# Reading a transposed block in another order, eight spare products, and maxima turned as whole tiles

## The chip, the cores and the metric

One core of a Trainium2 chip runs the kernel. The metric is the device time of one execution in microseconds, lower is better. TensorE (PE) multiplies and turns matrices, VectorE (DVE), ScalarE (ACT) and GpSimd (POOL) work on rows, and SyncE (SP) issues most of the transfers. Each engine runs its own list of instructions in order; semaphores join them.

## What the reference computes

Four blocks in a row act on x, of 2 batches, 512 tokens and 128 features, under a condition of 32 numbers per batch:

- An adapter whose two 128 x 128 weights depend on the condition: `dWd = ((h @ Wdd.T + bdd) * 0.1).reshape(B, 128, 128)`, the same for `dWu`, then `x + relu(x @ (Wd + dWd).T + bd) @ (Wu + dWu).T + bu`. Wdd and Wdu have 16384 rows of 32 numbers each, 2 MB apiece.
- Attention of 16 heads of 8 features after a conditioned norm, with a softmax over 512 keys, followed by a gated feed-forward layer of width 512.
- A feed-forward layer with a conditioned norm, a GELU gate, activations rounded to 8 bits and weights rounded to -1, 0 and 1.
- A layer norm with a conditioned shift.

```python
dWd = ((h_lang @ Wdd.T + bdd) * DELTA_SCALE).reshape(B, BN, D)
dWu = ((h_lang @ Wdu.T + bdu) * DELTA_SCALE).reshape(B, D, BN)
...
attn = jax.nn.softmax(scale * jnp.einsum('bnqd,bnkd->bnqk', q, k), axis=-1)
```

## The kernel before

**The opening.** SP loads Wdd (w = 0) and then Wdu (w = 1) in four pieces each (k = 0 to 3, 512 KB a piece) into `hyper`. VectorE turns each piece in blocks of 32 x 32 (`turn`, L1407 to L1410) into `hyperT`, in which each partition holds 32 rows q of 32 numbers; the four partition blocks hold four different sets of rows, which `cond_block` (the condition, set in four blocks on a diagonal) keeps apart. TensorE multiplies a piece in `hyper_product(w, k)` (L543 to L551): for each j of 4 it takes the numbers x*4 + j of all 32 rows, 8 x 32 = 256 columns, with `cond_block` as the stationary operand, into the 32 partitions of column tile j. So the four products of a j run side by side in the array. Float32 products take two instructions each, hence eight per piece. The result goes to a PSUM bank that two pieces share, laid out as 8 rows x of 64 numbers q.

ScalarE copies the products out (`hyper_out`, L1084 to L1089), TensorE turns them (`hyper_transpose`, L554 to L561), and VectorE adds them to the weights (`delta`, L1434). The order of TensorE's work in the opening is written out by hand at L602 to L623: products (0,0) and (0,1), the turns of four small weights (`transpose_small`, L518 to L524, which wait for loads issued by POOL), products (0,2) and (0,3), the conditioned columns (L526 to L532), product (1,0), the turns of w = 0, products (1,1) and (1,2), the turns of Wd and Wu with their biases (`transpose_l0`), product (1,3), the turns of x of batch 0 (`transpose_x`), and the turns of w = 1. From there follow the adapter (`l0_down`, `l0_up`), the turns of q, k, v, o and of the gate weight (`first_weight`, L595 to L600), and the first norm. The end of the last product also frees SP's next loads (L323 to L328: gate, hidden and both up weights) and POOL's memsets at L396 and L397, since these reuse the memory.

**The attention.** Two heads form a pair; there are 16 pairs. `Qst` and `Kst` hold queries and keys in rows of 64 partitions per head, split into high and low parts. For each pair and each of four tiles of 128 queries, `scores_for_max` (L717, products at L736) computes the scores and VectorE takes the row maximum (`row_max`, L1514). POOL splits the eight maxima of a row and pair into a rounded high and a low part (`split_max`, L412 to L420). Then the maxima must lie across the partitions as two rows per head of `Qst`, so that the second score product (`scores_for_exp`, L748) subtracts them. For the pairs below `ACROSS` = 4, `transpose_max` (L751 to L762) makes one product per tile of queries and head: the stationary operand is two columns (high and low), the moving one the unit matrix, and the result is two rows, 128 columns, at partition 32 or 96. ScalarE copies these rows into `Qst` (`max_out`, L1198 to L1206). For the other pairs a single turn and a transfer issued by SP do it. ScalarE takes the exponentials (L1293), and `values` (L768, L778) multiplies them with the values, four heads in four column tiles with contiguous columns.

What goes through the three PSUM banks of a ring (score tiles for the exponential, maxima, turned weights and others) has a fixed order, the list `TURNS`; the places of the maxima in it are set by `OPENING` and `AHEAD_OF` (L65 to L72), and TensorE's calls at L888 to L970 follow it by hand.

Of the kernel before, what the change touches and what calls it, by code (L numbers as in the profile page):

```python
# [7 lines left out]
ALU = mybir.AluOpType  # L8
# [3 lines left out]
F32R = mybir.dt.float32r  # L12
# [4 lines left out]
P = 128  # L17
B = 2
L = 512
D = 128  # L20
NT = L // P
H = 16
DH = D // H
C = 32
# [4 lines left out]
PARTS = 2  # L29
PAIRS = B * H // 2  # L30
PB_PAIRS = H // 2
SEP = 64
BLOCK = 2 * PARTS * DH
# [12 lines left out]
QP = D // PIECES  # L46
# [26 lines left out]
ACROSS = 4  # L73
# [14 lines left out]
def build(nc, x, cond, Wd, bd, Wu, bu, Wdd, bdd, Wdu, bdu, agw, abw, Wq, Wk, Wv, Wo, aaw, fgw, fbw,  # L88
          gate_w, hidden_w, out_w, out_b, faw, norm_w, up_w, down_w, ln_w, ln_b, lin_w, lin_b, out):
    with ExitStack() as ctx:  # L90
        def sb(name, shape, dt=F32):
            return ctx.enter_context(nc.sbuf_tensor(name, shape, dt))

        def sem(name):
            return ctx.enter_context(nc.semaphore(name))


        bank = [ctx.enter_context(nc.psum_tensor(f"bank{i}", [P, 1024 if i in (0, 2) else 512], F32))
                for i in (0, 2, 4, 5, 6, 7)]
        S_BUF = [bank[0], bank[1]]  # L100
        bank = [bank[0][:, 0:512], bank[0][:, 512:1024], bank[1][:, 0:512], bank[1][:, 512:1024],
                bank[2][:, :], bank[3][:, :], bank[4][:, :], bank[5][:, :]]
# [3 lines left out]
        def l0_bank(b, t):  # L106
# [5 lines left out]
        ident = sb("ident", [P, P])  # L112
# [8 lines left out]
        hyper = sb("hyper", [P, 2, D * C])  # L121
# [3 lines left out]
        cond_block = sb("cond_block", [P, C])  # L125
# [23 lines left out]
        maxes = sb("maxes", [P, 2, 2, NT])  # L149
        max_split = sb("max_split", [P, 2, 2, PARTS, NT])  # L150
# [21 lines left out]
        hyperT = spare[:, :].rearrange("p (w q r) -> p w q r", w=2, r=C)  # L172
# [10 lines left out]
        silu_s = hyper[:, 1, 0:1024].rearrange("p (r l) -> p r l", r=2)  # L183
        gelu_s = hyper[:, 1, 1024:2048].rearrange("p (r l) -> p r l", r=2)
        qk_full = hyper[:, 1, 2048:3072].rearrange("p (o l) -> p o l", o=2)
        parts_1 = hyper[:, 1, 0:2048].rearrange("p (o i l) -> p o i l", o=2, i=PARTS)
        downT = xnorm[:, :, :, :].rearrange("p b t d -> p b (t d)")
        o_tok = spare[:, 0:1024].rearrange("p (b t d) -> p b t d", b=B, t=NT)
# [10 lines left out]


        names = """constants_set ld_cond ld_x0 ld_x1 ld_ws0 ld_ws1 ld_l0 ld_qkvo ld_bd ld_bu ld_gh ld_out ld_up ld_down qk_lo m_evac ln_y0 ln_y1 ln_scaled
            ld_rows ident_set ident_ready  ones_ready identb_ready v_ones vst_zero w_sq_done
            rows_ready tanh_in tanh_done shift_steps shift_ready 
            down_steps down_q_ready s_maxed m_hi m_split ring_filled ring_done q_first k_first pv_done v_staged
            v_evac cond_tr x_tr ws_evac ws_tr crep_ready rows_mm hyper_turned hyper_mm hyper_out first_weight_tr first_weight_out
# [7 lines left out]
        S = {n: sem(n) for n in names}  # L213
# [14 lines left out]
        def hyper_bank(w, k):  # L228
            return (bank[k // 2], (bank[2], bank[2], bank[3], bank[5])[k])[w]
# [25 lines left out]
        def ring_bank(key):  # L255
            return RING_BANK[TURN[key] % RING]

        def ring_free(pe, key):
            if TURN[key] >= RING:
                pe.wait_ge(S["ring_done"], TURN[key] - RING + 1)  # L260
# [97 lines left out]
        def _(pool):  # L358
# [35 lines left out]
            fill_stacks(LAID, FILLED)  # L394
            pool.wait_ge(S["hyper_mm"], 2 * PIECES)
            pool.memset(Vaug[:, :, :, :, DH:DH + 1], 1.0).then_inc(S["v_ones"], 1)  # L396
            pool.memset(Vst[:, :, :, :, :], 0.0).then_inc(S["vst_zero"], 1)  # L397
            pool.wait_ge(S["vst_zero"], 1)

# [11 lines left out]

            def split_max(pair):  # L412
                slot = pair % 2
                mx, part = maxes[:, slot], max_split[:, slot]
                pool.wait_ge(S["s_maxed"], 4 * pair + 4)
                if pair >= 2:
                    pool.wait_ge(S["ring_filled"], TURN["max", pair - 2] + 1)
                pool.tensor_copy(part[:, :, 0, :].bitcast(F32R), mx).then_inc(S["m_hi"], 1)  # L418
                pool.wait_ge(S["m_hi"], pair + 1)
                pool.tensor_tensor(part[:, :, 1, :], mx, part[:, :, 0, :], ALU.subtract).then_inc(S["m_split"], 1)  # L420

            def stage_values(g, kcs=range(NT)):
                for kc in kcs:
# [24 lines left out]
            stage_values(0)  # L448
            split_second(1)
            split_max(2)  # L450
            split_max(3)
            for g in range(1, G):
# [52 lines left out]
        def _(pe):  # L505
# [12 lines left out]
            def transpose_small(half):  # L518
                pe.wait_ge(S[f"ld_ws{half}"], 16 * 4)
                if half:  # L520
                    pe.wait_ge(S["qkvo_evac"], 4)
                for n in range(4):
                    last = pe.transpose(bank[(7, 6)[half]][0:C, n * P:(n + 1) * P], small_w[:, 4 * half + n, :], ident[:, :])  # L523
                last.then_inc(S["ws_tr"], 1)  # L524
# [18 lines left out]
            def hyper_product(w, k):  # L543
                pe.wait_ge(S["hyper_turned"], PIECES * w + k + 1)
                pe.wait_ge(S["block_ready"], PB)
                turned = hyperT[:, w, QP * k:QP * (k + 1), :].rearrange("p q (x j) -> p j x q", j=4)
                rows_out = hyper_bank(w, k).rearrange("p (x q) -> p x q", q=2 * QP)
                for j in range(4):
                    last = pe.matmul(rows_out[C * j:C * (j + 1), :, QP * (k % 2):QP * (k % 2 + 1)], cond_block[:, :],  # L549
                                     turned[:, j], start=True, stop=True, tile_position=(0, C * j), skip_group_check=True)  # L550
                last.then_inc(S["hyper_mm"], 1)  # L551

# [42 lines left out]
            def first_weight():  # L595
# [3 lines left out]
                    last = pe.transpose(bank[7][:, m * P:(m + 1) * P], gate_hidden[:, 0, m, :], ident[:, :])  # L599
                last.then_inc(S["first_weight_tr"], 1)  # L600

            hyper_product(0, 0)  # L602
            hyper_product(0, 1)
            transpose_small(0)
            hyper_product(0, 2)
            hyper_product(0, 3)
            condition_columns(0)
            hyper_product(1, 0)
# [142 lines left out]
            def transpose_max(pair):  # L751
                key = "max", pair
                ring_free(pe, key)
                pe.wait_ge(S["m_split"], pair + 1)
                if pair < ACROSS:
                    for t in range(NT):
                        for i in range(2):
                            at = SEP * i + BLOCK
                            last = pe.matmul(ring_bank(key)[at:at + PARTS, t * P:(t + 1) * P], max_split[:, pair % 2, i, :, t],  # L759
                                             ident[:, :], start=True, stop=True, tile_position=(0, at), skip_group_check=True)  # L760
                    last.then_inc(S["ring_filled"], 1)
                    return  # L762
                pe.transpose(ring_bank(key)[0:2 * PARTS * NT, 0:P],  # L763
                             max_split[:, pair % 2].rearrange("p j i n -> p (j i n)"), ident[:, :]
                             ).then_inc(S["ring_filled"], 1)
# [317 lines left out]
        def _(act):  # L1083
            def hyper_out(w, ks):  # L1084
                act.wait_ge(S["hyper_mm"], PIECES * w + ks[-1] + 1)
                at, end = QP * (ks[0] % 2), QP * (ks[-1] % 2 + 1)
                src = hyper_bank(w, ks[0]).rearrange("p (x q) -> p x q", q=2 * QP)[:, :, at:end]
                half = 2 * QP * (ks[0] // 2)
                act.activation(hyper_rows[w][:, :, half + at:half + end], src, ACT.Copy).then_inc(S["hyper_out"], 1)  # L1089

# [680 lines left out]
```

## Time and profile before

| | us |
|---|---|
| median of 3 runs | 194.69 (194.47 to 194.88) |
| the profiled execution | 194.86 |
| its span, from the first to the last instruction | 193.1 |
| TensorE busy | 175.0 (91%) |
| VectorE busy | 146.1 (76%) |
| ScalarE busy | 135.7 (70%) |
| GpSimd busy | 56.3 (29%) |

All times in the views are microseconds from the start of the span, unless they are marked ns. A row of a timeline gives start, length, engine, line, operation, output and inputs, number of instructions, and in brackets the idle time before and what ended it. Instructions that follow one another at the same line are merged into one row. PEld is TensorE's weight load, which runs beside its products. A product's row lasts from its issue to its end, so rows of products that follow one another overlap.

### The profile page before, as it was taken

What the parts mean: (1) busy time and instruction counts of PE and PEld (TensorE: products, weight loads), DVE (VectorE), ACT (ScalarE), POOL (GpSimd) and SP (SyncE); (2) the same over time, 40 slices, a digit from 0 to 9 for tenths busy, and PEclk for the clock granted to TensorE, in tenths of its full rate; (3) what the DMA queues carried; (4) which work ended last, traced back from release to release, by engine and by line L of the source; (5) the groups of instructions that cost most, each with busy time, mean ns of one, the idle gap of its engine ahead of it and who ended that gap; (6) DMA issues with size and microseconds to landing.
All of it is one profiled execution on the core that took longest, in us unless ns stands there. A gap on an engine that the chain in (4) does not pass through costs nothing.

```text
span 193.1 us, 3654 instructions
## 1 busy us (share of the span) xinstructions
PE 175.0 (91%) x1201; PEld 85.2 (44%) x1201; DVE 146.1 (76%) x278; ACT 135.7 (70%) x304; POOL 56.3 (29%) x153
## 2 busy tenths in 40 slices
PE   0599989999999999999999999999999999999840
PEld 0043566453533345344333434445455846655420
DVE  2784566996666999898999989588846632599984
ACT  3031585889788678898889988776765458598890
POOL 8998200085410111111112111531102040012661
PEclk9999999999999999999999999999999999999995
DMA  5999725894999000000000000000000000000002
GB/s 169 362 392 333 148 107 160 277 238 118 290 274 217 14 3 2 4 2 3 5 2 2 5 0 1 8 2 0 5 0 0 0 3 0 0 0 0 5 2 109
DMA packets 7821, 15.74 MB, mean 82 GB/s; under 512 B 1210, under 2 KB 3194, under 8 KB 7546
## 3 DMA queue, kind: packets, MB, share of 16 engines
q1 hardware_dynamic: 7536, 15.37, 26.6%
q8 instruction: 10, 0.16, 0.4%
q0 software_dynamic: 256, 0.13, 0.3%
q14 instruction: 9, 0.07, 0.1%
q10 hardware_dynamic: 10, 0.00, 0.0%
HBM read 10.68 MB, written 4.72 MB: 80 GB/s over the span
## 4 chain that ended last, share of the span: by engine, by line
PE 79%; ACT 6%; DVE 6%; DMA 3%; issue 2%; POOL 1%; DVEq 0%; POOLq 0%; ACTq 0%
PE bank L778 17%; PE bank L748 15%; PE bank L736 8%; PE bank L1011 7%; PE bank L860 5%; PE bank L549 4%; DMA small_w<-in_L_cond_ffn_beta_w 3%; PE bank L985 3%; PE bank L759 2%; PE bank L660 1%; PE bank L638 1%; DVE maxes L1514 1%; ACT spare L1149 1%; PE bank L763 1%; PE bank L703 1%
## 5 line engine op out<-in xcount | busy, mean ns | idle before, releaser
L1514 DVE TENSOR_REDUCE maxes<-bank 128x2 f32<-128x1024 f32 x64 | 77.1, 1223 | 10.4 <-PE bank L736 10.0
L1293 ACT ACTIVATE probs<-bank 128x512 f32<-128x512 f32 x128 | 68.7, 600 | 13.8 <-PE bank L748 10.7
L748 PE MATMUL bank<-Qst,Kst 64*128 64x512 f32 x128 | 44.0, 465 | 0.0
L736 PE MATMUL bank<-Kst,Qst 64*128 64x512 f32 x128 | 39.7, 451 | 0.5 <-DVE maxes L1514 0.3
L778 PE MATMUL bank<-probs,Vst 128*32 128x256 f32 (+1 forms) x408 | 38.1, 445 | 0.0
L748 PEld LDWEIGHTS bank<-Qst,Kst 64*128 64x128 f32 x128 | 19.0, 183 | 25.2 <-ACT probs L1293 16.2
L418 POOL CAST max_split<-maxes 128x8 fp32r<-128x8 f32 x16 | 3.0, 190 | 73.3 <-DVE maxes L1514 73.3
L736 PEld LDWEIGHTS bank<-Kst,Qst 64*128 64x128 f32 x128 | 16.0, 184 | 5.8 <-DVE maxes L1514 4.8
L1011 PE MATMUL bank<-up_T,hT 128*128 128x512 f32 x32 | 14.9, 599 | 0.0
L860 PE MATMUL bank<-hT,gate_hiddenT 128*128 128x512 f32 x32 | 14.9, 599 | 0.0
L778 PEld LDWEIGHTS bank<-probs,Vst 128*32 128x32 f32 x408 | 8.0, 108 | 15.6 <-ACT probs L1293 8.2
L549 PE MATMUL bank<-spare,cond_block 128*32 128x256 f32 x64 | 9.8, 710 | 3.9 <-DVE spare L1409 3.9
L1409 DVE STREAM_TRANSPOSE spare<-hyper 128x1024 f32<-128x1024 f32 x8 | 9.8, 1240 | 2.6 <-DMA hyper<-in_L_cond_Wdd 2.2
L1559 DVE TENSOR_TENSOR spare<-bank,hyper 128x512 f32<-128x512 f32 x8 | 5.4, 687 | 5.1 <-PE bank L860 2.8
L471 POOL TENSOR_TENSOR spare<-x_tok,out_bias 128x512 f32<-128x512 f32 x2 | 3.0, 1525 | 18.8 <-DVE x_tok L1552 18.8
L985 PE MATMUL bank<-out_T,spare 128*128 128x128 f32 x64 | 8.2, 278 | 0.3 <-DVE spare L1559 0.2
L860 PEld LDWEIGHTS bank<-hT,gate_hiddenT 128*128 128x128 f32 x32 | 5.6, 190 | 5.8 <-issue 4.8
L985 PEld LDWEIGHTS bank<-out_T,spare 128*128 128x128 f32 x64 | 7.6, 192 | 1.1 <-issue 0.5
L492 POOL TENSOR_SCALAR deq<-absmax,absw 128x1 f32<-128x1 f32 x8 | 2.3, 290 | 18.9 <-DVE absmax L1585 18.9
L1011 PEld LDWEIGHTS bank<-up_T,hT 128*128 128x128 f32 x32 | 5.6, 190 | 4.8 <-issue 4.8
L428 POOL COPY Vst<-spare 128x36 f32<-128x36 f32 x32 | 5.9, 219 | 5.6 <-PE bank L778 5.6
L1101 ACT ACTIVATE small_wT<-bank 32x512 f32<-32x512 f32 x2 | 1.2, 591 | 8.2 <-PE bank L523 8.2
(209 smaller groups left out, 268.3 us busy)
## 6 DMA issues: line engine op xcount, KB each, us to landing
hyper<-in_L_cond_Wdd SPq DMA_DIRECT2D x4, 512.0 KB, 5.7
hyper<-in_L_cond_Wdu SPq DMA_DIRECT2D x4, 512.0 KB, 9.3
kept_rows<-Qst SPq DMA_DIRECT2D x8, 256.0 KB, 3.7
kept_rows<-hyper SPq DMA_DIRECT2D x8, 256.0 KB, 3.2
Qst<-kept_rows SPq DMA_DIRECT2D x2, 512.0 KB, 8.3
Kst<-kept_rows SPq DMA_DIRECT2D x2, 512.0 KB, 9.1
Qst<-kept_rows SPq DMA_DIRECT2D x2, 320.0 KB, 4.4
Kst<-kept_rows SPq DMA_DIRECT2D x2, 320.0 KB, 6.1
```

The costliest lines, as they stand in the source:

```text
L428: pool.tensor_copy(Vst[:, g % BG, kc, :, at:at + DH + 1], Vaug[:, g, kc, :, :]).then_inc(S["v_staged"], 1)
L549: last = pe.matmul(rows_out[C * j:C * (j + 1), :, QP * (k % 2):QP * (k % 2 + 1)], cond_block[:, :], turned[:, j], start=True, stop=True, t ...
L736: mm = pe.matmul(S_BUF[n % 2][:, i * L:(i + 1) * L], Qst[at:at + SEP, pair, t * P:(t + 1) * P], Kst[at:at + SEP, pair, :], start=True, sto ...
L748: pe.matmul(ring_bank(key), Kst[at:at + SEP, pair, c * P:(c + 1) * P], Qst[at:at + SEP, pair, :], start=True, stop=True).then_inc(S["ring_ ...
L778: mm = pe.matmul(OT_BANK[VW * j:VW * (j + 1), at:end], Vst[:, g % BG, c, j, :], probs[:, c % 2, j, at:end], start=g % BG == 0 and c == 0 a ...
L860: pe.matmul(PAIRS[n % 2][s], gate_hiddenT[:, s, m * P:(m + 1) * P], hT[:, b, :], start=True, stop=True).then_inc(S[("gate_mm", "hidden_mm" ...
L985: return pe.matmul(bank[1 + t % 3][:, 0:D], actT[:, b, m, t * P:(t + 1) * P], out_T[:, b, m, :], start=m == 0, stop=m == M - 1)
L1011: pe.matmul(PAIRS[n % 2][s], hT[:, b, t * P:(t + 1) * P], up_T[:, s, :], start=True, stop=True).then_inc(S[signal], 1)
L1293: act.activation(probs[:, c % 2, j, :], ring_bank(("e", g, c, j)), ACT.Exp, scale=ATTN_SCALE).then_inc(S["ring_done"], 1)
L1409: dve.transpose(hyperT[:, w, QP * k:QP * (k + 1), :].rearrange("p q r -> p (q r)"), hyper[:, w, QP * C * k:QP * C * (k + 1)]).then_inc(S[" ...
L1514: dve.tensor_reduce(maxes[:, pair % 2, :, t], S_BUF[n % 2][:, :].rearrange("p (q k) -> p q k", k=L), AX_X, ALU.max).then_inc(S["s_maxed"], 1)
L1559: dve.tensor_tensor(actT[:, b, m, :], (bank[0], bank[6])[n % 2], silu_s[:, n % 2, :], ALU.mult).then_inc(S["act_done"], 1)
```

## The change

It has three parts.

- `hyper_product` reads the same 256 columns of a j in another order: the inner loop goes over the 8 numbers x, which are 16 bytes apart, and the outer one over the 32 rows q, 128 bytes apart. Before, the inner loop went over q and the outer one over x. The product is written as one contiguous half of the bank, laid out (q x), and `hyper_out` reads it back from PSUM with x outside and q inside, in steps of 8 numbers, so that what it writes is laid out as before.
- Eight spare products of the unit matrix with itself (128 columns, two instructions each) are put into TensorE's opening: six ahead of (0,0), one ahead of (0,1), one ahead of (0,3). They write to a bank that is used later, and nothing reads them.
- For pairs 0 to 3 the split maxima go to columns 32, 33, 96 and 97 of a tile of 128 columns per tile of queries, `max_wide`, that POOL has set to zero before, and TensorE turns four whole tiles per pair. The result in the ring bank has the same rows at the same partitions.

```diff
@@ -183,6 +183,7 @@
+        max_wide = hyper[:, 0, 2048:2048 + 2 * NT * P].rearrange("p (s t m) -> p s t m", s=2, t=NT)
@@ -394,6 +395,7 @@
             pool.memset(Vaug[:, :, :, :, DH:DH + 1], 1.0).then_inc(S["v_ones"], 1)
+            pool.memset(hyper[:, 0, 2048:2048 + 2 * NT * P], 0.0).then_inc(S["wide_zero"], 1)
             pool.memset(Vst[:, :, :, :, :], 0.0).then_inc(S["vst_zero"], 1)
@@ -411,13 +413,19 @@
             def split_max(pair):
                 slot = pair % 2
-                mx, part = maxes[:, slot], max_split[:, slot]
+                mx = maxes[:, slot]
                 pool.wait_ge(S["s_maxed"], 4 * pair + 4)
                 if pair >= 2:
                     pool.wait_ge(S["ring_filled"], TURN["max", pair - 2] + 1)
-                pool.tensor_copy(part[:, :, 0, :].bitcast(F32R), mx).then_inc(S["m_hi"], 1)
+                if pair < ACROSS:
+                    pool.wait_ge(S["wide_zero"], 1)
+                    rows_of = max_wide[:, slot].rearrange("p t (i m) -> p i t m", i=2)
+                    high, low = rows_of[:, :, :, BLOCK], rows_of[:, :, :, BLOCK + 1]
+                else:
+                    high, low = max_split[:, slot, :, 0, :], max_split[:, slot, :, 1, :]
+                pool.tensor_copy(high.bitcast(F32R), mx).then_inc(S["m_hi"], 1)
                 pool.wait_ge(S["m_hi"], pair + 1)
-                pool.tensor_tensor(part[:, :, 1, :], mx, part[:, :, 0, :], ALU.subtract).then_inc(S["m_split"], 1)
+                pool.tensor_tensor(low, mx, high, ALU.subtract).then_inc(S["m_split"], 1)
@@ -543,10 +551,10 @@
-                turned = hyperT[:, w, QP * k:QP * (k + 1), :].rearrange("p q (x j) -> p j x q", j=4)
-                rows_out = hyper_bank(w, k).rearrange("p (x q) -> p x q", q=2 * QP)
+                turned = hyperT[:, w, QP * k:QP * (k + 1), :].rearrange("p q (x j) -> p j q x", j=4)
+                at, end = L // 2 * (k % 2), L // 2 * (k % 2 + 1)
                 for j in range(4):
-                    last = pe.matmul(rows_out[C * j:C * (j + 1), :, QP * (k % 2):QP * (k % 2 + 1)], cond_block[:, :],
+                    last = pe.matmul(hyper_bank(w, k)[C * j:C * (j + 1), at:end], cond_block[:, :],
                                      turned[:, j], start=True, stop=True, tile_position=(0, C * j), skip_group_check=True)
@@ -599,10 +607,17 @@
+            def spare_products(n):
+                for _ in range(n):
+                    pe.matmul(bank[4][:, 0:P], ident[:, :], ident[:, :], start=True, stop=True)
+
+            spare_products(6)
             hyper_product(0, 0)
+            spare_products(1)
             hyper_product(0, 1)
             transpose_small(0)
             hyper_product(0, 2)
+            spare_products(1)
             hyper_product(0, 3)
@@ -754,10 +769,7 @@
                     for t in range(NT):
-                        for i in range(2):
-                            at = SEP * i + BLOCK
-                            last = pe.matmul(ring_bank(key)[at:at + PARTS, t * P:(t + 1) * P], max_split[:, pair % 2, i, :, t],
-                                             ident[:, :], start=True, stop=True, tile_position=(0, at), skip_group_check=True)
+                        last = pe.transpose(ring_bank(key)[:, t * P:(t + 1) * P], max_wide[:, pair % 2, t, :], ident[:, :])
@@ -1084,7 +1096,7 @@
-                src = hyper_bank(w, ks[0]).rearrange("p (x q) -> p x q", q=2 * QP)[:, :, at:end]
+                src = hyper_bank(w, ks[0]).rearrange("p (q x) -> p x q", q=2 * QP)[:, :, at:end]
```

## Rows read from the trace of the kernel before

**Rows 1.** The page's chain of waits, share of the span by engine.

```profile
PE 79%; ACT 6%; DVE 6%; DMA 3%; issue 2%; POOL 1%; DVEq 0%; POOLq 0%; ACTq 0%
```

**Rows 2.** The chain of waits in order of time, opening: start, length, what.

```profile
3.60 6.28 DMA small_w<-in_L_cond_ffn_beta_w
...
10.96 2.19 PE bank L549 x13
...
14.13 1.24 PE bank L549 x8
...
16.39 2.30 PE bank L549 x12
```

**Rows 3.** Timeline of TensorE, the first products and two turns of small weights.

```profile
6.29 2.54 PE L549 MATMUL bank<-spare,cond_block 128*32 128x256 f32 x16 [3.91 <-DVE spare L1409]
9.92 1.04 PE L523 MATMUL bank<-ident,small_w 128*32 128x128 f32 x4 [1.09 <-DMA small_w<-in_L_cond_ffn_beta_w]
...
30.00 0.60 PE L523 MATMUL bank<-ident,small_w 128*32 128x128 f32 x4
```

**Rows 4.** The chain of waits around the maxima of pairs 0 and 2.

```profile
39.14 1.04 PE bank L759 x16
...
40.62 0.59 PE bank L667 x4
...
52.14 0.97 PE bank L759 x16
```

**Rows 5.** Four-tile products: min/median/max in ns by line, and one timeline row of L778.

```profile
L549 PE MATMUL bank<-spare,cond_block x64: 610/712/788, 6.3 to 19.8; 128*32 128x256 f32 x64
...
50.65 1.06 PE L778 MATMUL bank<-probs,Vst 128*32 128x512 f32 x8
...
L778 PE MATMUL bank<-probs,Vst x8: 592/604/617, 50.6 to 51.1; 128*32 128x512 f32 x8
```

**Rows 6.** Weight loads, min/median/max in ns; `probs` there is read in 16-byte steps.

```profile
L638 PEld LDWEIGHTS bank<-ident,spare x12: 138/140/142, 71.2 to 109.3; 128*128 128x128 f32 x12
...
L638 PEld LDWEIGHTS bank<-ident,probs x4: 198/212/222, 48.3 to 48.6; 128*128 128x128 f32 x4
...
L759 PEld LDWEIGHTS bank<-ident,max_split x64: 81/85/85, 39.1 to 58.4; 128*2 128x2 f32 x64
```

**Rows 7.** Timeline of VectorE, the turns of the pieces of Wdu.

```profile
11.37 2.47 DVE L1409 STREAM_TRANSPOSE spare<-hyper 128x1024 f32<-128x1024 f32 x2 [0.47 <-DMA hyper<-in_L_cond_Wdu]
...
14.25 2.37 DVE L1409 STREAM_TRANSPOSE spare<-hyper 128x1024 f32<-128x1024 f32 x2
```

**Rows 8.** Gate load and its user, timeline; stretch: busy by engine, clock, DMA, GB/s.

```profile
20.58 0.33 SPq L325 DMA_DIRECT2D spare<-in_L_cond_gate_w  x1
...
25.14 0.60 PE L599 MATMUL bank<-ident,spare 128*128 128x128 f32 x4
...
22.00:24.00 2.00, 1.71 (x12) 1.29 (x11) 1.10 (x5) 0.84 (x2) 0.00 (x0) 1.00 0.86 222
```

**Rows 9.** Timeline of ScalarE, the last copy of products and two stepped and unstepped pairs.

```profile
20.59 0.38 ACT L1089 ACTIVATE hyper<-bank 128x256 f32<-128x256 f32 x1 [0.61 <-PE bank L549]
...
25.93 0.42 ACT L1119 ACTIVATE qkvoT<-bank 128x128 f32<-128x128 f32 x2
...
28.03 0.43 ACT L1119 ACTIVATE qkvoT<-bank 128x128 f32<-128x128 f32 x2
```

**Rows 10.** Timeline of POOL, the memset of Vst and the first split of maxima.

```profile
20.79 1.02 POOL L397 MEMSET Vst<- 128x1024 f32 x1
38.51 0.19 POOL L418 CAST max_split<-maxes 128x8 fp32r<-128x8 f32 x1 [16.70 <-DVE maxes L1514]
38.79 0.21 POOL L420 TENSOR_TENSOR max_split<-maxes,max_split 128x8 f32<-128x8 f32 x1
```

**Rows 11.** The page's group of score products: busy, mean ns, idle time before, releaser.

```profile
L736 PE MATMUL bank<-Kst,Qst 64*128 64x512 f32 x128 | 39.7, 451 | 0.5 <-DVE maxes L1514 0.3
```

**Rows 12.** Timeline of TensorE, the first score product.

```profile
33.07 0.49 PE L736 MATMUL bank<-Kst,Qst 64*128 64x512 f32 x2
```

More of the change, by code:

```diff
@@ L201, in build @@
         names = """constants_set ld_cond ld_x0 ld_x1 ld_ws0 ld_ws1 ld_l0 ld_qkvo ld_bd ld_bu ld_gh ld_out ld_up ld_down qk_lo m_evac ln_y0 ln_y1 ln_scaled
-            ld_rows ident_set ident_ready  ones_ready identb_ready v_ones vst_zero w_sq_done
+            ld_rows ident_set ident_ready  ones_ready identb_ready v_ones vst_zero wide_zero w_sq_done
             rows_ready tanh_in tanh_done shift_steps shift_ready
```

## The prediction

> **What bounds the kernel now.** I read the page's chain of waits first: it gives TensorE 79% of the span [rows 1]. A microsecond taken out of TensorE's queue is worth a microsecond wherever nothing else is late, so the question is local: what ends last at the two places that the diff touches.
>
> The first is the opening. The chain in order of time [rows 2] shows there a load, the fourth small weight, which lands at 9.88, and from then on TensorE alone: the turns of small weights, the products at L549 of pieces (0,2) and (0,3), the columns, product (1,0), turns, products (1,1) and (1,2), turns, product (1,3). Products (0,0) and (0,1) are not in it: they start at 6.29, and TensorE idles 1.09 before that load [rows 3], so making them shorter shows nowhere. The second place is the turning of the maxima of pairs 0 to 3 at L759: four pieces of the chain, of 0.97 to 1.04 each, where four whole turns cost 0.59 [rows 4].
>
> **The read order of the products.** A piece is two passes; in each, four column tiles take 256 columns side by side. In the chain a single piece costs 1.24 and a double one 2.30 [rows 2]: two passes cost 1.06, one 0.53, and fill and drain 0.2 a piece. The same four-tile form with contiguous columns is L778: eight instructions of 512 columns span 1.06, the last of them lasting 0.60, so the second pass starts 0.46 after the first [rows 5], which is 0.23 for 256 columns. The present order costs 2.3 times the contiguous one.
>
> No row has moving data 16 bytes apart. Below, a pass can't come under the contiguous 0.23, since its columns stay; above, the old 0.53 or worse isn't excluded. The nearest rows are weight loads: the columns of the output weight, 16 bytes apart, load in a median of 212 ns, contiguous ones in 140, two columns in 85 [rows 6]. Adding the 72 ns per 128 columns to 0.23 gives 0.37; reading them as a rate (127 ns above the two-column load, for 128) gives 0.25. I take 0.30, between these.
>
> The Trainium skill speaks against this part (Advanced Engine Details and Errata, SBUF Cachelines): two hits on a 16-byte line are needed to hide the access, and a new line for each element is penalised. By that rule 16 bytes is no better than 128, a pass stays at 0.53 and this part gives nothing. The trace agrees that such a step has a price (212 against 140); how it compares with 128 bytes no row shows.
>
> At 0.30 a single piece costs 0.8 and a double 1.4. On the chain (1,0) saves 0.44, (1,1) with (1,2) 0.9, (1,3) 0.44: **1.8**. Pieces (0,2) and (0,3) were one run of 2.19. Now a spare product stands between: two instructions at 0.15 (a quarter of the 0.60 for four turns, [rows 3]), and one more fill and drain, so 0.8 + 0.3 + 0.8, and some 0.2 because the first part still runs at the lower clock (below): 0.1 saved. What is late next? VectorE's turns end at 13.84 and 16.62 [rows 7], and the products want them at about 14.9 and 17.3; they hide until the front has given 3.0. The front gives **1.9**.
>
> Behind the last product, (1,3), stand SP's loads of gate, hidden and up weights, issued from 20.58 on, and POOL's memsets. The loads move ahead with it. Their first user, L599, starts at 25.14 without a wait [rows 8] and would start at 23.2. If older loads keep the DMA engines until 20.6, so that none starts before its present time, the two times 256 KB of gate and hidden weights need some 2.4 at the 222 GB/s of the stretch from 22 to 24 [rows 8], that is until 23.0. I give it nothing, 0.3 at worst.
>
> ScalarE now reads the products from PSUM in steps of 32 bytes. The q and k copies read in steps of 64: 0.42 for two, and the unstepped v and o copies 0.43 [rows 9]. Nothing, then; doubled, the last copy of 0.38 [rows 9] alone would be on the path, with 0.3 of it past the turns of x.
>
> **The spare products.** Six stand ahead of (0,0): twelve instructions, at the 0.26 that one of the slow turns takes [rows 3] 3.1, from 2.4 to 5.5. TensorE idles there, 3.91 before 6.29 [rows 3], so they cost nothing; the seventh lies in the idle 1.09. What they can give is clock. The windows view prints a full granted clock all through the opening, but the four turns of small weights take 1.04 at 9.92 and 0.60 at 30.00 [rows 3], like the lower level, 1.2 GHz, of the two (1.2 and 2.4 GHz); ahead of the first TensorE had worked from 6.29 to 8.83 and idled. If the spares raise the clock before 9.92, these turns give 0.44 and (0,2) another 0.2. No row tells whether; I take nothing and keep 0.6 for the low end.
>
> **The maxima.** Sixteen two-column instructions a pair become four turns: 0.97 to 1.04 against 0.59 [rows 4], 0.4 a pair. Bounds: the sixteen run in two tiles at 0.065 each, which for four whole turns would be 0.52, a gain of 0.5; with another change of the array's form, 0.2, the gain is 0.2. Pairs 2 and 3 pass it on whole. At pair 0, ScalarE is as late as TensorE, and row maxima run without gaps on VectorE; at pair 1 the next score product waits for ScalarE's copy, which frees the maxima's rows. I keep 0.5 for these two. **1.3** in all, 0.9 to 1.6.
>
> Added on POOL: one memset of Vst's size, 1.02, ahead of Vst's own; POOL then idles 16.70 until the first maxima [rows 10], and without that cover it would cost 1.02. The split's two steps write the same eight values a row, now scattered: 0.19 and 0.21 [rows 10], nearly all fixed cost, when 1024 values take 1.02; 0.1 more at worst, and only pairs 0 and 3 wait for it. The new wait for the zeroed tile has split_max(0) behind it on POOL, and TensorE's first turn of maxima behind that, long after the memset.
>
> **Sum.** 1.9 + 1.3 = 3.2. The profiled execution took 194.86 (span 193.1), 0.17 over the median; against the median of 194.69 this is 191.5. Later work only moves in time: the score products L736 idle 0.5 in the whole span and none of it for a load [rows 11].
>
> **Rivals.** (1) The products are held by how many separate places they read, however far apart these lie, so a pass stays at 0.53. The front then loses the broken run, 0.5, against the maxima's 1.3: 193.9, or 193.5 with an early clock. For it: stepped weights do cost. Against: they cost 1.0 ns a column, and the products now take 2.05. Chance 0.25. The Trainium skill's rule above would make it this case. (2) The reads gain, the maxima's turns don't, since ScalarE or VectorE is late at each of them: 192.8. For it: pairs 0 and 1 are close to that; against: pairs 2 and 3 aren't. Chance 0.06. (3) **Slower:** the four tiles read neighbouring words, and now also lines in sequence; if these collide, a pass costs more than 0.53. Twelve passes lie on the path from (0,2) on, so from 0.53 + 0.8/12, about 0.6, the maxima no longer pay for it; at 0.8 it is 3.2 + 0.5 - 1.3 = 2.4 longer, 197.1. For it: no row shows such a read. Against: the 212 ns. Chance 0.06.
>
> **How the numbers follow.** The forecast has 0.63, with a range of its own: passes of 0.23 and an early clock, capped at 3.0 by VectorE, with 1.6 from the maxima, give 190.1; passes of 0.37 cost 0.8, the maxima's low end 0.4: 192.7. The whole range reaches to rival 1 and its spread, 190.1 to 194.2; rival 3 and the tails are left out. A measurement here tells some 0.2%, 0.4 us, from no change. Faster takes the forecast, rival 2 and most of rival 1, 0.88; the rest of rival 1 is within it, 0.06; slower 0.06.
>
> **What would show it.** Right: the L549 median near 0.5 instead of 0.71 [rows 5]; SP's gate load issued near 18.7 instead of 20.58 [rows 8]; the first score product near 31.2 instead of 33.07 [rows 12]; no two-column instruction for the maxima, and four turns of some 0.6 in its place; everything after 60 us 3.2 earlier. Rival 1: the L549 median still 0.7. Rival 2: gaps ahead of the score products that wait for ScalarE or VectorE between 36 and 60. Wrong altogether: an L549 median above 0.72, or TensorE waiting at L599's successor for the gate weights, or the small turns' slow pace lasting longer than now.

## The result, and the profile after

The changed kernel takes 193.17 us (median of 4 runs, 192.93 to 193.31) against 194.59 for the kernel before beside it: ratio 0.9929, interval 0.9913 to 0.9945, a gain of 1.4 us. The forecast was 191.5, a gain of 3.1 on the 194.59. The measured time lies inside the prediction's whole range, 190.1 to 194.2, and outside the forecast's own, 190.1 to 192.7.

The profiled execution has a span of 191.1, 1.9 under the span of before. I first ask where that gain arises. This is TensorE's timeline of the kernel after, to be held against [rows 3] and [rows 12]. The columns are start, length, engine, line and operation, and L557, L612 and L531 are the products, the spare products and the turns of small weights.

```profile
9.72 0.61 PE L531 MATMUL bank<-ident,small_w 128*32 128x128 f32 x4 [0.82 <-DMA small_w<-in_L_cond_ffn_beta_w]
10.26 1.09 PE L557 MATMUL bank<-spare,cond_block 128*32 128x256 f32 x8
11.28 0.49 PE L612 MATMUL bank<-ident 128*128 128x128 f32 x2
11.70 1.09 PE L557 MATMUL bank<-spare,cond_block 128*32 128x256 f32 x8
12.72 1.05 PE L538 MATMUL bank<-condT,small_wT 32*128 32x2 f32 x8
13.70 1.09 PE L557 MATMUL bank<-spare,cond_block 128*32 128x256 f32 x8
...
15.74 1.99 PE L557 MATMUL bank<-spare,cond_block 128*32 128x256 f32 x16
...
23.50 0.60 PE L600 MATMUL bank<-ident,probs 128*128 128x128 f32 x4
24.82 0.66 PE L607 MATMUL bank<-ident,spare 128*128 128x128 f32 x4 [0.72 <-DMA spare<-in_L_cond_hidden_w]
...
32.32 0.50 PE L751 MATMUL bank<-Kst,Qst 64*128 64x512 f32 x2
```

Read from start to start, against the same work in the trace of before:

- The fourth small weight lands 0.20 earlier; the change has no part in that.
- The small turns need 0.54 to the next product instead of 0.97: 0.43 gained. This is the pace of the higher of the clock's two levels, 1.2 and 2.4 GHz. The granted clock reads 1.00 all through the opening in both traces, so the level is inferred from the pace, here and below.
- The run (0,2), spare product, (0,3) takes 2.46, from 10.26 to 12.72. Before, it took 2.19: 0.27 lost.
- (1,0) takes 1.02 for 1.24, (1,1) with (1,2) 1.92 for 2.30, (1,3) 1.02 for 1.25: 0.83 gained, where the forecast had 1.8.
- So far this is 1.2. Then the turns of the gate weight, L607 (L599 before), wait 0.72 for the hidden weights, which they don't read. The first score product starts at 32.32 instead of 33.07 [rows 12], 0.75 earlier; 0.44 of the 1.2 is lost to that wait.

The chain of waits of the kernel after shows the load of the hidden weights, which the chain of before did not have, and the turned maxima (now L772) with four instructions each, where [rows 4] have sixteen:

```profile
19.77 5.01 DMA spare<-in_L_cond_hidden_w
...
38.49 0.63 PE bank L772 x4
...
50.87 0.59 PE bank L772 x4
...
56.25 0.63 PE bank L772 x4
```

From the first row maximum of pair 0 to that of pair 5 the gain grows from 0.75 to 1.88, in steps of 0.18, 0.33, 0.22 and 0.40 from pair 1 on: the maxima gave 1.13. After that nothing more is gained or lost: the end comes 1.93 earlier.

The group of the products, minimum, median and maximum in ns, answers to [rows 5]; it is 629 where 712 stood and 500 was forecast:

```profile
L557 PE MATMUL bank<-spare,cond_block x64: 616/629/636, 6.4 to 18.7; 128*32 128x256 f32 x64
```

### The profile page after: what moved, and what is told of

It reads as the page before. It is cut to its first block, busy times and chain, and to the rows that moved or that the text cites. A ratio compares the mean times of both kernels' runs of the same rounds, so it can differ in the third digit from the quotient of the medians.

```text
span 191.1 us, 3593 instructions
## 1 busy us (share of the span) xinstructions
PE 175.2 (92%) x1169; PEld 87.0 (46%) x1169; DVE 146.0 (76%) x278; ACT 135.8 (71%) x304; POOL 57.3 (30%) x154
## 2 busy tenths in 40 slices
DMA packets 7821, 15.74 MB, mean 82 GB/s; under 512 B 1210, under 2 KB 3194, under 8 KB 7546
## 4 chain that ended last, share of the span: by engine, by line
PE 75%; DVE 9%; DMA 6%; ACT 5%; issue 2%; POOL 2%; SPq 0%; DVEq 0%; POOLq 0%; ACTq 0%
PE bank L790 18%; PE bank L763 15%; PE bank L751 7%; PE bank L1023 7%; PE bank L872 5%; DVE maxes L1526 4%; DMA small_w<-in_L_cond_ffn_beta_w 3%; PE bank L557 3%; PE bank L997 3%; DMA spare<-in_L_cond_hidden_w 3%; PE bank L675 1%; PE bank L653 1%; PE bank L775 1%; DVE spare L1571 1%; PE bank L689 1%
## 5 line engine op out<-in xcount | busy, mean ns | idle before, releaser
L426 POOL CAST max_split<-maxes 128x8 fp32r<-128x8 f32 x12 | 2.3, 192 | 49.2 <-DVE maxes L1526 49.2
L557 PE MATMUL bank<-spare,cond_block 128*32 128x256 f32 x64 | 8.5, 625 | 1.0 <-DVE spare L1421 1.0
L426 POOL CAST hyper<-maxes 128x8 fp32r<-128x8 f32 x4 | 0.8, 198 | 22.7 <-DVE maxes L1526 22.6
```

The costliest lines, as they stand in the source:

```text
L557: last = pe.matmul(hyper_bank(w, k)[C * j:C * (j + 1), at:end], cond_block[:, :], turned[:, j], start=True, stop=True, tile_position=(0, C ...
```

## The experiments

Times are medians against the kernel before on the same chip; e1 to e4, e5 to e8 and f9 to f12 ran on three chips. The metric is the device time; a gain that only the span shows is called one of the span. The span (first to last instruction) of the runs of before is 192.6 to 192.7 in the median on every chip used. The span was the steadier measure: 1.8 us lie outside it in most runs, but 1.8 to 3.1 in the versions that have spare products and a new read order together. No view shows where that comes from, and it stays open.

| run | us | ratio, interval | span: median (all) |
|---|---|---|---|
| e1 whole turns alone | 193.49 | 0.9939 (0.9924 to 0.9955) | 191.65 (191.1 to 192.1) |
| e2 read order alone | 194.50 | 0.9991 (0.9970 to 1.0011) | 192.65 (191.4 to 193.6) |
| e3 spares alone | 195.05 | 1.0032 (1.0020 to 1.0044) | 193.2 (192.9 to 193.7) |
| e4 after, L607 waits for its own load | 193.20 | 0.9929 (0.9909 to 0.9949) | 190.85 (190.8 to 191.2) |
| e5 after, row loads later | 193.46 | 0.9945 (0.9927 to 0.9964) | 191.15 (190.6 to 191.4) |
| e7 pieces turned apart | 194.94 | 1.0013 (0.9988 to 1.0038) | 192.35 (191.8 to 193.2) |
| e8 e5 without the spare in the run | 192.68 | 0.9904 (0.9883 to 0.9926) | 190.4 (190.2 to 190.7) |
| f9 before, row loads later | 194.24 | 0.9992 (0.9981 to 1.0003) | 192.45 (192.1 to 193.0) |
| f10 read order, row loads later | 193.39 | 0.9960 (0.9939 to 0.9981) | 191.6 (191.5 to 193.8) |
| f11 e5 without any spare | 192.69 | 0.9921 (0.9891 to 0.9951) | 190.85 (190.3 to 192.4) |
| f12 whole turns, row loads later | 193.34 | 0.9940 (0.9927 to 0.9954) | 191.5 (191.4 to 191.7) |

The after kernel itself stands at a span of 191.2 (190.9 to 191.4). The one run of e6, with forty more products, took 206.78; only its rows are used.

### Each part alone

e1 is the kernel before with the edits at `split_max`, `transpose_max` and the memset; e2 has those at `hyper_product` and `hyper_out`, e3 the three calls of `spare_products`.

> The kernel before with the four whole turns of maxima per pair and nothing else. Theory (each part keeps its own price): the trace of the changed kernel has 1.13 us gained between the first score product and pair 3, so 1.1 to 1.3 less than before, 193.3 to 193.5. Rival (the turns gain only because the front moved other work under them): under 0.5 less, 194.1 or more.

> The kernel before with the new read order and the copies that go with it, no spare products, old maxima. Theory (a pass falls from 0.53 to 0.45, not to 0.30): 12 passes on the path times 0.08, 0.7 to 1.0 less than before, 193.6 to 193.9, with the L549 median near 0.63. Rival (the front gained by the clock alone): within 0.2 of before, 194.4 to 194.8, and passes that are as long as before wherever the clock is the same.

> The kernel before with the eight spare products and nothing else. Theory (the clock rises before 9.9 and gives 0.44 at the small turns, some 0.1 at the first piece, and the spare between two pieces takes 0.5 back): within 0.3 of before, 194.3 to 194.7, with the four small turns at 0.6. Rival (the clock carries the gain of the front): 0.8 or more less, 193.8 or under.

The whole turns alone give 0.95 of span, inside the forecast's 0.9 to 1.6. The read order alone gives nothing that can be told from zero, where 0.7 to 1.0 was expected. The spares alone cost 0.6, where 0.3 at most was expected. In the profiled e2 the front was ahead, with the last turns of x at 23.26, and then gave it back:

```profile
23.26 0.60 PE L592 MATMUL bank<-ident,probs 128*128 128x128 f32 x4
25.25 0.66 PE L599 MATMUL bank<-ident,spare 128*128 128x128 f32 x4 [1.39 <-DMA spare<-in_L_cond_hidden_w]
```

That is the wait which the forecast priced at "nothing, 0.3 at worst". In e3 the run (0,2), spare, (0,3) goes from 10.48 to 13.36, 2.88 for 2.19 before. The break costs 0.69 there, more than the 0.43 that the faster small turns give back. The two profiles reach the first score product together, at 33.07; the profiled execution of before, with a span of 193.1, is itself on the slow side of its runs. The columns after the broken run start at 13.36:

```profile
10.48 1.26 PE L549 MATMUL bank<-spare,cond_block 128*32 128x256 f32 x8
11.68 0.49 PE L604 MATMUL bank<-ident 128*128 128x128 f32 x2
12.10 1.33 PE L549 MATMUL bank<-spare,cond_block 128*32 128x256 f32 x8
```

### What a pass costs

e6 is the changed kernel with forty more products after (1,3): ten read orders, four products of 256 columns each (eight instructions). Nothing reads what they write. One of the ten:

```diff
+            for j in range(4):
+                pe.matmul(bank[4][C * j:C * (j + 1), 0:256], cond_block[:, :], flat[:, j:1024:4], start=True, stop=True, tile_position=(0, C * j), skip_group_check=True)
```

> The changed kernel with forty products more behind the last piece, which read 256 columns each in ten orders and write to a bank that nothing reads; the time is of no interest. Pitch of one pass of four tiles. Theory (the step sets the price, by how many elements of a 16-byte line are used one after the other): contiguous 0.22, 8-byte step about 0.22 to 0.25, 16 bytes 0.45, 32 bytes 0.45 or more, runs of 8 elements 0.25 to 0.3, 128 bytes inside 0.53. Rival (the four tiles share one read path, so the price is that of all lines that they open): 16 bytes costs more on four pieces than on the same lines, and a single tile reads 16 and 128 bytes at the contiguous pitch of 0.22 to 0.25.

The timeline of TensorE in e6. In order: contiguous; 8 bytes apart; 16 bytes, the four tiles on neighbouring words of the same lines; 16 bytes, the tiles on four separate pieces; 32 bytes; the old order (128 bytes); runs of 8 numbers, 128 bytes apart; and then on one column tile alone, one after the other, contiguous, 16 bytes and the old order.

```profile
19.45 0.63 PE L631 MATMUL bank<-spare,cond_block 128*32 128x256 f32 x8
19.91 0.64 PE L633 MATMUL bank<-spare,cond_block 128*32 128x256 f32 x8
20.36 1.09 PE L635 MATMUL bank<-spare,cond_block 128*32 128x256 f32 x8
21.24 1.11 PE L637 MATMUL bank<-spare,cond_block 128*32 128x256 f32 x8
22.15 1.14 PE L639 MATMUL bank<-spare,cond_block 128*32 128x256 f32 x8
23.07 1.29 PE L641 MATMUL bank<-spare,cond_block 128*32 128x256 f32 x8
24.04 0.76 PE L643 MATMUL bank<-spare,cond_block 128*32 128x256 f32 x8
24.59 1.89 PE L645 MATMUL bank<-spare,cond_block 128*32 128x256 f32 x8
26.31 3.77 PE L647 MATMUL bank<-spare,cond_block 128*32 128x256 f32 x8
29.91 3.65 PE L649 MATMUL bank<-spare,cond_block 128*32 128x256 f32 x8
```

From start to start, two passes take 0.46 contiguous, 0.45 at 8 bytes, and 0.88 to 0.92 at 16 or 32 bytes. So with an even step a pass is 0.23 or about 0.45, with nothing between; runs of 8 numbers (L643) take 0.28. That the tiles share lines (L635) or don't (L637) changes nothing, so the collision of rival 3 doesn't show. One tile alone pays the same: eight instructions take 1.72 contiguous and 3.60 at 16 bytes, 0.215 and 0.45 each, and the old order costs no more there, 3.57. Only with four tiles at work is the old order dearer than 16 bytes, 1.29 against 1.09 in the row. The price falls on a stream that takes one number from each 16 bytes, for one tile alone as for four, and the old order has a smaller one on top when four streams run. What causes the smaller one is not shown.

This is what the Trainium skill says (Advanced Engine Details and Errata, SBUF Cachelines): two hits on a 16-byte line are needed for full performance. The trace agrees: with two numbers to a line (8 bytes apart) the pass costs 0.23, with one number to a line 0.45.

e7 tries to have the contiguous pass: VectorE writes its turned piece in the order in which TensorE reads it. It has the moved row loads of e5 and no spare inside the run.

```diff
-                dve.transpose(hyperT[:, w, QP * k:QP * (k + 1), :].rearrange("p q r -> p (q r)"),
-                              hyper[:, w, QP * C * k:QP * C * (k + 1)])
+                dve.transpose(hyperT[:, w, QP * k:QP * (k + 1), :].rearrange("p q r -> p (q r)").rearrange("p (j q x) -> p q x j", j=4, q=QP),
+                              hyper[:, w, QP * C * k:QP * C * (k + 1)].rearrange("p (q x j) -> p q x j", x=8, j=4))
```

> The changed kernel with VectorE writing each turned piece so that the 256 numbers of a tile lie one after another (the products then read without a step), the rows loaded late as in the run with late rows, and no spare product between pieces (0,2) and (0,3). Theory (the step is the price): passes of 0.22 to 0.25, and if VectorE's scattered write costs nothing, TensorE's front ends 2 us earlier than in the changed kernel, as far as VectorE's turns and the loads let it; span 189.0 to 190.3. Rival (a write in steps costs VectorE as a read does TensorE): VectorE's turns take 1.5 to 2.5 instead of 1.25 and become what the front waits for, span 191 or more.

No gain: 1.0013, with an interval across 1. In the group of VectorE's turns (busy, mean ns of one) a turn takes 1955 ns where it took some 1240 [rows 7], and TensorE waits for it; its timeline stands behind.

```profile
L1420 DVE STREAM_TRANSPOSE spare<-hyper 128x1024 f32<-128x1024 f32 x8 | 14.7, 1955 | 1.3 <-DMA hyper<-in_L_cond_Wdd 1.3
```

```profile
12.45 1.08 PE L557 MATMUL bank<-spare,cond_block 128*32 128x256 f32 x8 [0.46 <-DVE spare L1420]
13.46 1.86 PE L538 MATMUL bank<-condT,small_wT 32*128 32x2 f32 x8
...
18.16 1.86 PE L557 MATMUL bank<-spare,cond_block 128*32 128x256 f32 x16
...
20.54 0.64 PE L557 MATMUL bank<-spare,cond_block 128*32 128x256 f32 x8
```

The columns L538 take 1.86, not 1.05, and a contiguous piece 1.08, not 0.64, as at the lower clock level. Only the last piece shows the contiguous pace. So the saving on TensorE went to a slower VectorE and a lower pace of TensorE. Why the pace stayed low to 19.95 is not shown. VectorE's last turn ends just ahead of that, at 19.70, so that its scattered writing held TensorE back is not excluded; against it, the small turns take 1.03 here and 1.04 in the kernel before, where VectorE writes without steps.

### The loads behind the front

e4 gives the gate load a semaphore of its own, so that L607 no longer waits for the hidden weights. e5 takes another way: SP's four broadcast loads of rows move behind the gate, hidden and up loads.

```diff
-                pe.wait_ge(S["ld_gh"], 32)
+                pe.wait_ge(S["ld_gate"], 16)
```

```diff
-            for n, v in enumerate((out_b, ln_w, ln_b, lin_b)):
-                sp.dma_start(row_in[:, n + 1, :], ...)
...
                 sp.dma_start(up_nat[:, s], ...)
+            for n, v in enumerate((out_b, ln_w, ln_b, lin_b)):
+                sp.dma_start(row_in[:, n + 1, :], ...)
```

> The changed kernel, with the first turn of the gate weight waiting for the gate load alone and no longer for the hidden weights' load behind it. Theory (the load took back what the front gave: TensorE waits 0.72 at the turn, and the score products come 0.44 less early than the turns of w = 1): 0.4 to 0.7 less than the changed kernel, 192.5 to 192.8, no wait at the turn. Rival (the first norm on ScalarE and VectorE would have ended as late anyway): within 0.2 of the changed kernel, 193.0 to 193.3.

> The changed kernel with SP's four broadcast loads of rows issued behind the gate, hidden and up loads instead of ahead of them. Theory (these loads hold the transfer engines at 40 to 140 GB/s from 19.5 to 22 and keep the hidden weights from landing before 24.8, which caps whatever the front gains): the hidden weights land before 23.5, TensorE does not wait at the turn of the gate weight, the first score product comes 0.4 to 0.6 earlier than in the changed kernel, span 190.6 to 190.9. Rival (the landing is set by something else, such as the loads' own rate): hidden weights still at 24.5 or later, span as in the changed kernel, 191.2.

Neither profile shows the wait:

```profile
24.27 0.60 PE L607 MATMUL bank<-ident,spare 128*128 128x128 f32 x4
```

```profile
23.89 0.60 PE L607 MATMUL bank<-ident,spare 128*128 128x128 f32 x4
```

The first is e4, the second e5. The span of e4, 190.85, is 0.35 under that of after. But in e4's profile the hidden weights, issued at 20.10, took 3.5 and had landed at 23.6, so the old semaphore would not have made L607 wait there either: what the semaphore alone gives is not shown. In e5 the hidden weights, issued at 19.73, take 2.9 and land at some 22.6; in after they were issued at 19.77 and took 5.01. The stretches from 20 to 24 (busy times by engine, granted clock, DMA share, GB/s), first after, then e5:

```profile
20.00:22.00 2.00, 1.81 (x12) 1.35 (x11) 1.63 (x6) 1.08 (x3) 1.52 (x2) 1.00 0.47 101
22.00:24.00 2.00, 1.90 (x16) 1.80 (x16) 1.11 (x5) 1.11 (x6) 0.00 (x0) 1.00 1.01 362
```

```profile
20.00:22.00 2.00, 1.76 (x12) 1.31 (x10) 1.59 (x6) 1.08 (x3) 1.47 (x2) 1.00 0.82 231
22.00:24.00 2.00, 1.95 (x17) 1.98 (x18) 1.16 (x5) 1.11 (x7) 0.00 (x0) 1.00 0.98 253
```

In these two traces, with the row loads ahead in the queue, the engines move 101 GB/s at a share of 0.47 after the gate load has been issued (before: 57 at 0.52 in the same stretch); with them behind, 231.

The time from issue to landing tells it over all traces. With the row loads ahead, the hidden weights take from 3.4 (e1) to 5.7 (e2), and issuing them earlier did not make them land earlier: 20.95 in before, landing at some 24.95; 19.77 in after, 24.78; 19.53 in e2, 25.21. In e4 they came earlier all the same, so the delay differs between executions. With the row loads behind, they take 2.9 to 3.6 in all seven traces.

Yet e4 and e5 are not faster than after by device time, 193.20 and 193.46 to 193.17, and e5 hardly by span, 191.15 to 191.2: the 0.5 by which its profiled execution is shorter (190.6) isn't found in all its runs. More of it lies outside the span in these runs (2.4 and 2.6 in the median, against 1.8 in most runs of after).

### The read order once the load is out of the way

f9 moves the row loads in the kernel before; f10 adds the read order; f12 has the whole turns instead; f11 has both; e8 is f11 with the six spares ahead of (0,0) and the one ahead of (0,1), but none inside the run.

> The kernel before with nothing but SP's four broadcast row loads moved behind the gate, hidden and up loads. If the late load only takes away what the shorter front would have given, this alone gives nothing, since the gate turn at 25.14 did not wait for a load: a span within 0.3 of the kernel before, first score product within 0.3 of 33.07, the hidden load landing near 23.5 instead of 24.95. Rival: the row loads held up other work as well (the loads of the opening, or x), and the move is a gain of its own of 0.5 or more, that has nothing to do with the change.

> New read order and the moved row loads, no spares, old maxima. The read order alone moved the median span by nothing and had TensorE wait 1.39 for the hidden weights. If that wait was what hid its gain, this gives 1.0 to 1.4 against the kernel before, no wait at the gate turn, first score product at 31.7 to 32.1. Rival: the opening is then held by another late thing (VectorE's turns, ScalarE's copies), the first score product stays at 32.5 or later and the gain is under 0.4.

> Whole turns for the maxima and the moved row loads, old read order, no spares. With the run that has the new order as well this prices the read order inside the best version. Theory: span as with the whole turns alone, 191.65, within 0.3, so the order is worth 0.8 to 1.2 there. Rival: the order is worth under 0.4 also where no load is late.

> The changed kernel with the moved row loads and without any of the eight spare products. Theory: the spares give the small turns 0.43 by an earlier rise of the granted clock and cost 0.4 to 0.5 where one stands between two pieces; with none the small turns take 1.04 again, so this is 0.2 to 0.5 slower than the version that keeps six and one (span near 190.8 against 190.4). Rival: the clock rises as early without them in most executions, and the span is within 0.2 of that version or below it.

> The run with late rows, without the spare product between pieces (0,2) and (0,3); six spares ahead of (0,0) and one ahead of (0,1) stay. Theory (that spare breaks a run of passes and costs 0.4 to 0.5 on the path): 0.4 less than with late rows, span 190.2 to 190.5. Rival (the products wait there for VectorE's turn anyway): within 0.1 of the run with late rows.

The moved loads alone give 0.15 of span, nothing by ratio. With them, the read order gives 0.85 (192.45 to 191.6), where without them it gave nothing (192.6 to 192.65). The late load explains this: TensorE waits 1.39 for it in e2 and not at all in f10. How large the hidden gain is stays rough, as e2 and f10 scatter and their ratio intervals overlap; f10 was expected to gain 1.0 to 1.4. In the presence of the whole turns the order gives 0.65 (f12 to f11). That is under the 0.8 to 1.2 expected, and f11 scatters so widely that it isn't told from zero.

That scatter shows what the spares may do. Nine of the twelve runs of f10 have spans of 191.5 to 191.7, and three 192.5, 192.6 and 193.8. The profiled one is a 192.5. TensorE in f10, and behind it in f11, also without spares:

```profile
9.95 1.04 PE L523 MATMUL bank<-ident,small_w 128*32 128x128 f32 x4 [1.21 <-DMA small_w<-in_L_cond_ffn_beta_w]
10.91 2.02 PE L549 MATMUL bank<-spare,cond_block 128*32 128x256 f32 x16
12.86 1.56 PE L530 MATMUL bank<-condT,small_wT 32*128 32x2 f32 x8
...
16.39 2.02 PE L549 MATMUL bank<-spare,cond_block 128*32 128x256 f32 x16
```

```profile
10.12 0.61 PE L531 MATMUL bank<-ident,small_w 128*32 128x128 f32 x4 [1.42 <-DMA small_w<-in_L_cond_ffn_beta_w]
10.66 2.00 PE L557 MATMUL bank<-spare,cond_block 128*32 128x256 f32 x16
12.59 1.05 PE L538 MATMUL bank<-condT,small_wT 32*128 32x2 f32 x8
```

The turns take 1.04 or 0.61, the columns 1.56 or 1.05: 0.94 together, about the distance of 192.5 and 192.6 from the nine; nothing here explains the 193.8. Without spares the higher level came in time in some executions (f11, and the profiles of e1 and f9, whose small turns take 0.61 as well), in the middle of the small turns in f12 (0.80) and late in others (before, e2, f10). With the seven spares of e8, all six spans lie within 190.2 to 190.7; without any (f11) they go from 190.3 to 192.4. That the spares narrow the spread rests on these six runs of each, on two chips. The f11 rows also price the break: (0,2) and (0,3) unbroken take 1.93 (10.66 to 12.59), against 2.46 with a spare between. That is 0.53, the spare's own time included.

e8 has the lowest median, 192.68, 0.5 under the changed kernel; by device time it isn't told apart from f11, and its interval overlaps that of after. By span it is 0.8 under after. So no run shows that the spares shorten the device time.

## Why the forecast was too high

**Where the gain is.** TensorE did bound both places, and what was won there reached the end: 0.75 at the first score product and 1.13 at the maxima make 1.88 of the 1.93. In the forecast's terms the front had 1.9. The pass gave 0.97 less, the broken run 0.37 less, and the wait took 0.44. The clock, at which the forecast had nothing, gave 0.43, and 0.20 came from the earlier landing of the fourth small weight, which is luck. This sums to 0.75.

**The pass, the main miss.** I priced a pass at 16 bytes at 0.30, between the contiguous 0.23 and the old 0.53. It costs 0.45, so the four pieces of w = 1 gave 0.83, not 1.8. The bounds, 0.23 and 0.53, held. The choice between them came from the weight loads, 72 ns per 128 columns, and the moving data here don't follow those: 0.45 lies above even the 0.37 with which the forecast's own range was formed. The time came out near rival 1's 193.5, though passes did get shorter. By the Trainium skill's rule (Advanced Engine Details and Errata, SBUF Cachelines), which I had cited against this part, a pass would have stayed at 0.53. It is nearer than my 0.30, but not the whole: four tiles pay 0.08 less at 16 bytes than in the old order, and there the measurement decides.

**The gate and hidden loads, the second miss.** I gave their wait "nothing, 0.3 at worst", with a landing at 23.0 worked out from 222 GB/s. It was 24.78. I took the rate of a stretch in which the loads were moving and used it for one in which they stood behind older loads (57 GB/s in the kernel before from 20 to 22). I also priced L599's "first user" without its code: it waits for both loads, 32 on one semaphore, and reads one. In the kernel before, the second had landed only some 0.2 ahead of L599, at 24.95 to 25.14, so there was next to nothing to give. The cost was 0.44 in the profile of after; in the read order alone, e2, it was 1.39 of waiting, and no gain was left in the medians.

**The run broken by the spare.** I had 0.1 gained and it lost 0.27. The break itself was put at 0.5 and measured 0.53. The rest is the pass, and the "0.2 because the first part still runs at the lower clock" does not exist: in f10 the same sixteen instructions take 2.02 at either pace of the neighbouring turns.

**The clock.** I took nothing for it and kept 0.6. The profile of after has 0.43 on the small turns. In the medians it is probably less, since the profiled execution of before, late in its clock, has a span of 193.1 where the runs of before have 192.6. This 0.5 is also the distance between the 1.9 by which the two profiles differ and the 1.4 of the medians. That the clock makes the 0.5 is not shown.

**The maxima.** 1.3 forecast, 0.9 as the low end; 1.13 in the profile, 0.95 by the run alone. The mechanism held, four turns of 0.59 to 0.63. The first two steps of the gain make 0.51, the 0.5 kept for pairs 0 and 1; the other two make 0.62 where 0.8 was put: pair 3 passed its 0.40 on whole, pair 2 only 0.22.

**What was costed at nothing and was nothing.** ScalarE's copies of the products take 0.38 to 0.39 for 256 columns as before [rows 9]. The memset added on POOL (1.02) lies ahead of 16 us of idle time, and the two steps of the split take 0.20 and 0.22 [rows 10]. VectorE's turns of Wdu stayed hidden: they end at 13.93 and 16.56, and products (1,1) and (1,3) start at 15.74 and 18.25.

## What to carry to other kernels

Price a strided read of moving data by how many numbers it takes from each 16 bytes, not by the distance: float32 numbers 8 bytes apart were free here, 16, 32 and 128 bytes apart all cost about double or more. Before a stretch of the bounding engine is shortened, look up the next load that it will meet, what stands ahead of that load in its queue, and whether the wait asks for more than the instruction reads. A gain that is zero alone may be hidden by one late load: move the load out of the way and measure again before the part is given up.

## What was not expected of the hardware

- At the lower pace a contiguous pass costs nearly as much as one of 16 bytes: in e7 sixteen contiguous instructions take 1.86, in f10 sixteen at 16-byte steps 2.02, at either pace. Of the two, only the contiguous read gets faster with the pace (0.64 for eight instead of 1.08).
- A run of 8 numbers per 128 bytes is nearly as good as a contiguous read: 0.55 for two passes from start to start, against 0.46.
- Versions with the same opening reach the higher pace at different times, worth 0.94 between the openings of f10 and f11. With a few spare products ahead of the first real ones the spans spread less (e8, 0.5 in six runs, against 2.1 in f11). They do not secure the pace: e7 has the same seven and was at the lower pace to about 20 us.
